# The V projection moved from between two stackings to the place ahead of the product of probabilities and V

## The diff under test

In TensorE's step of both attention layers `project_v(g + 1)` is issued behind `stack(g + 1, 1)` and not ahead of it. Nothing else changes, on this engine or another.

```diff
@@ -472,8 +472,8 @@
             if exists(g + -2):
                 project_o(g + -2)
             if exists(g + 1):
+                stack(g + 1, 1)
                 project_v(g + 1)
-                stack(g + 1, 1)
             if exists(g + -1):
                 values(g + -1, 1)
             if exists(g + 1):
```

## What the kernel has to compute

```python
q, k, v = shape(ln(x) @ wq), shape(ctx @ wk), shape(ctx @ wv)   # 16 heads of 8
scores = einsum('bhtd,bhsd->bhts', q, k) + bias                 # layer 1: scaled, biased projections, no bias table
weights = softmax(scores, axis=-1)
attn = einsum('bhts,bhsd->bhtd', weights, v)
x = x + merge_heads(attn) @ wo
```

## Baseline

| what | value |
|---|---|
| median of three runs | 1954.61 us (1952.17 to 1956.08) |
| the profiled execution's own time | 1957.94 us |
| its span | 1956.1 us |
| granted TensorE clock, mean | 0.977 |
| TensorE busy | 1868.1 us (96%) |
| VectorE busy | 1464.1 us (75%) |
| ScalarE busy | 1256.3 us (64%) |
| GpSimd busy | 925.3 us (47%) |

### Profiler output for the unedited kernel

One profiled execution on the slowest core, in us unless ns is written; L12 is line 12 of the kernel. 1 busy time (PEld: TensorE's weight loads), 2 busy tenths in 40 slices (PEclk: granted clock), 3 DMA queues, 4 the chain that ended last, 5 costly groups with the idle time before them and its releaser, 6 DMA issues. The chain is left out here.

```text
span 1956.1 us, 47247 instructions
## 1 busy us (share of the span) xinstructions
PE 1868.1 (96%) x14720; PEld 1558.8 (80%) x14720; DVE 1464.1 (75%) x3571; ACT 1256.3 (64%) x2204; POOL 925.3 (47%) x903
## 2 busy tenths in 40 slices
PE   7999999779999999999999799999988999999998
PEld 6888888658888877888878588888876777777776
DVE  3999999867777777777676477777776777777776
ACT  3777777556666666666665477787865665665664
POOL 4444444225555555565555332323223555555555
PEclk9999999879999999999999799999988999999999
DMA  2333343410000001000001133333441011001000
GB/s 81 95 98 98 95 101 93 132 52 17 17 17 17 17 16 33 16 17 17 16 11 57 39 93 97 96 99 94 101 117 43 18 33 34 21 27 32 22 21 22
DMA packets 136848, 103.77 MB, mean 53 GB/s; under 512 B 11041, under 2 KB 127265, under 8 KB 136097
## 3 DMA queue, kind: packets, MB, share of 16 engines
q1 hardware_dynamic: 136736, 102.48, 19.7%
HBM read 52.11 MB, written 16.78 MB: 35 GB/s over the span
## 5 line engine op out<-in xcount | busy, mean ns | idle before, releaser
L1437 POOL TENSOR_TENSOR ff_hl<-probs,ff_hh 128x512 fp32r<-128x512 f32 x320 | 415.6, 1299 | 446.6 <-ACT ff_hh L1127 446.6
L1118 ACT ACTIVATE probs<-bank,bgu 128x512 f32<-128x512 f32 x272 | 187.2, 688 | 180.6 <-PE bank L993 177.6
L1127 ACT CAST ff_hh<-probs 128x512 fp32r<-128x512 f32 x320 | 197.2, 616 | 108.1 <-DVE probs L1331 56.2
L376 PE MATMUL bank<-qk,wd 128*128 128x256 f32 x1024 | 193.2, 312 | 21.3 <-DVE qk L622 8.0
L1437 POOL TENSOR_TENSOR kstage<-probs,kstage 128x512 fp32r<-128x512 f32 x128 | 165.9, 1296 | 66.9 <-ACT kstage L1127 66.7
L991 PE MATMUL bank<-ff_xTh,wg 128*128 128x512 f32 x448 | 188.3, 420 | 0.4
L1013 PE MATMUL bank<-ff_combT,sel 128*128 128x512 f32 x416 | 171.0, 411 | 9.2 <-DVE probs L1331 7.4
L376 PEld LDWEIGHTS bank<-qk,wd 128*128 128x128 f32 x1024 | 142.7, 196 | 44.5 <-issue 18.6
L992 PE MATMUL bank<-ff_xTl,wg 128*128 128x512 f32 x448 | 177.9, 397 | 0.0
L992 PE MATMUL bank<-ff_xTl,wu 128*128 128x512 f32 x448 | 177.8, 397 | 0.0
L991 PE MATMUL bank<-ff_xTh,wu 128*128 128x512 f32 x448 | 177.4, 396 | 0.0
(11 more groups left out here) (160 smaller groups left out, 4612.1 us busy)
## 6 DMA issues: line engine op xcount, KB each, us to landing
kst<-kstage SPq DMA_DIRECT2D x256, 128.0 KB, 2.3
ctx<-in_ctx SPq DMA_DIRECT2D x64, 128.0 KB, 2.2
x<-xnew SPq DMA_DIRECT2D x64, 128.0 KB, 1.9
ff_x<-x SPq DMA_DIRECT2D x32, 256.0 KB, 3.1
ff_xres<-x SPq DMA_DIRECT2D x32, 256.0 KB, 3.3
x<-in_x SPq DMA_DIRECT2D x32, 128.0 KB, 2.3
xres<-in_x SPq DMA_DIRECT2D x32, 128.0 KB, 2.2
x<-ff_xnew SPq DMA_DIRECT2D x16, 256.0 KB, 2.4
```

The costliest lines, as they stand in the source:

```text
L376: last = nc.tensor.matmul(out, mem.stack[:, i, part, 2 * (n % 2) + jj, :], mem.qk[:, part, i * AN:(i + 1) * AN], start=(part == 0), stop=( ...
L1118: nc.scalar.activation(activated[:, n], gate_ps[n], act_fn, bias=mem.bgu[:, 0, b:b + 1])\
L1127: nc.scalar.copy(hh[b % LAG], hid[:, n]).then_inc(h_hi, 1)
L1437: nc.gpsimd.tensor_tensor(hl[b % LAG], hid[:, n], hh[b % LAG].bitcast(F32), ALU.subtract).then_inc(h_lo, 1)
```

## On the chip

Change in run time: +0.56%.

| | before | after |
|---|---|---|
| median, same chip, five runs each | 1953.17 us (1952.17 to 1956.08) | 1964.97 us (1961.77 to 1965.83) |
| profiled execution's own time | 1957.94 us | 1961.77 us |
| its span | 1956.1 us | 1959.9 us |
| granted TensorE clock, mean | 0.977 | 0.981 |
| TensorE busy | 1868.1 us (96%) | 1858.2 us (95%) |

The kernel became slower: the ratio is 1.0056, with a 95% interval of 1.0041 to 1.0071, or 8 to 14 us.

A forecast was written before the change was run, and what follows sets the result against it. The prediction took TensorE to bound both attention layers. It added 64 x 0.37 = 23.7 us at the stackings, took off 7 us for the first layer's exponential wait, leaving about 16.6 us: 1971 us, range 1960 to 1980 us.

The forecast's parts named there:

- TensorE bounds the attention steps: Both attention layers: TensorE runs almost without a gap; a delay between two stackings reaches the end unless a later wait absorbs it.
- the second stacking would start 1.47 us behind the first: TensorE's step: ScalarE's copy starts 0.83 us behind the first stacking, and the second stacking follows that start by 0.64 us.
- the values would go on to hold TensorE 0.75 us: Before the third stacking: values keep 0.75 us, making first to third stacking 3.50 us against 3.13, 0.37 us more per step.
- already covered: ScalarE's second copy, where V moves to: taken as covered before the change, and its no longer ending the values' gap given nothing.
- the first layer would take some of it in at the wait for the exponential: First layer, transpose of the probabilities: its 0.22 us wait for the exponential shrinks first, counted as 32 x 0.22 = 7 us.
- the exponential's chain begin ahead of the delay: First layer: the chain leading to the awaited exponential was said to begin ahead of the delay, so the wait there shrinks first.
- the relief: First layer: the shrinking wait for the exponential, counted as 7 us off the added time.
- the forecast of +16.6 us: Whole kernel: 23.7 us added at the stackings less 7 us at the first layer's wait, about 16.6 us left.
- cost term: Both layers, first to third stacking: 0.37 us more in each of 64 steps, 23.7 us.
- The way to the other side: Changes between narrow and 128-wide tiles: one drain saved; 0.45 us a step would give 1949 us; rows leave 0.1; faster 0.07.

## Afterwards

### Why the prediction was right or wrong

The main cause, outright: with the V projection gone from between the first two stackings, TensorE waits for ScalarE's 0.59 us copy of the shared PSUM bank in every one of the 40 steps that were read. From the output projection's start to the second stacking's it takes 0.91 us (first layer) and 0.88 us (second), where the output projection held TensorE 0.54 us while V followed it: 0.37 and 0.34 us lost per step. A wait of 0.13 us at ScalarE's second copy went away, so the stretch from the first to the third stacking grew by 0.24 and 0.21 us, and the whole step by 0.161 and 0.199 us. Shortening the two copies of stacked K from 0.59 to 0.17 us (16 of 512 columns, the rest of the keys left out) turned the order round: the changed order took 1944.65 us, the old order 1949.7 us.

- **That TensorE bounds the attention steps and waits there for the stackings' copies: right in the second layer, in part in the first.** The time lost, 11.1 to 11.8 us between the medians, agrees with the step differences, 32 x (0.161 + 0.199) = 11.5 us. In the second layer the step grew by what its stretch of stackings grew (0.20 against 0.21 us). In the first layer every other step also waits for the exponential behind VectorE's part of the softmax.
- **That the second stacking would start 1.47 us behind the first, when the copy ends: right.** In the trace after it is 1.47 us in the first layer and 1.42 us in the second, where ScalarE gets to the copy sooner in every other step.
- **That the values would go on to hold TensorE 0.75 us, so 3.50 us in all: wrong, and the larger of the two terms that were mis-sized.** The prediction called ScalarE's second copy "already covered" and gave the end of its wait nothing. Its own rows show the copy over at 212.82 and the third stacking at 212.87, so it was not covered, and it is worth 0.13 us. The gap fell to 0.62 us in the changed kernel, and also in the old order when only the copies were shortened, so it had been a wait for ScalarE. Mainly therefore the cost from first to third stacking is +0.24 and +0.21 us and not +0.37 us, 14.4 us over 64 steps and not 23.7 us; the rest is the earlier copy in the second layer.
- **That the first layer would take some of it in at the wait for the exponential: right in kind, too large.** The prediction counted 0.22 us in each of 32 steps, 7 us. Only every other step there waited, with 0.19 us of TensorE's time, and 0.02 us of it are left: the first layer's step grew by 0.161 us where its stackings cost 0.243 us, so 32 x 0.08 = 2.6 us. Nor does the exponential's chain begin ahead of the delay. VectorE places V behind the `values` of the step before, and the transposes follow that placement by 12.29 to 12.31 us in all six kernels; as the values now start 0.36 us later in their step, the exponential came later too.
- **What the number owes to luck.** The cost was 9.3 us too high and the relief 4.4 us too high. The two errors pull against each other, so the forecast of +16.6 us lies nearer to the measured 11 to 12 us than its cost term did.
- **The way to the other side, time saved by putting narrow tiles together: real, but not where it could help.** It could not give back 0.45 us a step. The output projection held TensorE 0.54 us ahead of V and at most 0.42 us ahead of a stacking, so the change saves at least 0.11 us, close to the 0.1 us that the prediction left room for. But the saving falls into the stretch whose end the copy decides, so with the full copy nothing of it shows; with short copies the new order's stretch was 0.04 us (first layer) and 0.08 us (second) shorter, and its step 0.03 and 0.08 us.
- **The amount of work between the stackings is what counts, not V as such.** With V left in place and the output projection moved behind the second stacking, TensorE waited for the same copy, and the kernel took 1958.79 us against 1953.9 us. With V cut in two, half ahead and half behind, the wait was gone and the kernel took 1957.17 us, 3 us above before, because two halves cost 0.76 us where one piece costs 0.61 us.

### What to carry to other kernels

When two steps of one engine share a buffer that another engine has to empty between them, the work placed in between is cover: before moving a call out of such a gap, compare the copy's end with what is left there. Count both ends of the move: the same call may remove a wait where it arrives, and a gap that looks like an engine's own pace can be such a wait (here 0.75 us held 0.13 us of it). A wait elsewhere in the step takes in part of a delay only in those steps that have it, so look at more than one step before multiplying by all. Ask also where the awaited chain begins: here it began behind the delayed call, one step earlier, on an engine with hardly any idle time.

### What the runs showed of the hardware that I had not expected

The V projection's 16 instructions hold TensorE 0.61 us in one piece, and 0.38 us for each half of 8. By these two numbers about 0.15 us of a narrow set does not shrink with its length (an estimate: 2 x 0.38 - 0.61). The traces don't show what this time is made of.

In the first layer every other step took 10.90 to 11.00 us in all six kernels, whatever the stackings took, while the steps between them moved from 10.49 to 10.87 us. A step time averaged over the layer hides this. Two steps together follow one number in all six, the start of the `values` within the shorter step:

| kernel | start of the values, us | two steps, us | difference |
|---|---|---|---|
| before | 4.77 | 21.53 | 16.76 |
| after | 5.13 | 21.85 | 16.72 |
| V in two halves | 4.92 | 21.65 | 16.73 |
| output projection moved instead | 4.97 | 21.70 | 16.72 |
| order of before, short copies | 4.78 | 21.50 | 16.72 |
| order of after, short copies | 4.72 | 21.45 | 16.72 |

The constant part holds VectorE's placement of V, its softmax work, the exponential and the transposes that wait for it. So in this layer a change ahead of the values in the shorter step counts half, since it comes once in two steps, and a change between them and the awaited transposes is lost in the wait. In the changed kernel the values start 0.36 us later, of which VectorE's being busy until then takes in 0.04 us: 0.32 us in two steps, the measured 0.161 us in one. No run here changes VectorE's work, so that the layer would speed up with it is not shown.
